# Two transformer layers on one core: feed-forward products in scaled fp16 halves, another order of the set-up, and second products in odd slots only

## The edit

- **fp16 parts.** Weights, router weights, tokens and hidden values are kept as two fp16 parts in place of two fp32r parts. To keep them in fp16's range they are scaled by powers of two: tokens by 2^11 (`X_SCALE`, in the copy out of PSUM), weights and hidden values by factors that VectorE derives from the weights' largest values (`weight_maxima` in four steps, `part_maxima`, `whole_maxima`, `all_scales`; TensorE transposes and spreads the maxima, two new bank turns "w" and "u" a layer). POOL multiplies the raw weights in place before splitting them; scales are taken back in `hidden`, `logit_rows` and `add_y`.
- **Buffers.** `h32` two, `hT` three, raw weights of a whole layer (two tiles of 8192 bytes a partition), `xraw` a tile of its own. A layer's weights come in two loads, in steps 0 and 12 (`W_AT`), and layer 0's are split two chunks a step in steps 6 to 9.
- **Slots.** In layer 0 pieces go into odd slots only, two each, three in slot 7; in the tail they come two slots after their chunk.
- **Set-up.** Keys of the first heads are projected, split, written and read back ahead of the queries (`FIRST_KEYS`, `first_keys_in`); the first read of query rows is in two parts, of which the first scores await the first (`stk_first`); wk, the context and the projection biases are loaded by ScalarE's queue; an Exp on four values loads ScalarE's table early; the first `parts` of queries waits for `rowany` alone; POOL makes the key rows, `spread` and `penT` first of all and the ones of `v_sb` in two halves later.

```diff
+    W_AT = (0, 12)
+    TOP, X_SCALE = 2.0**14, 2.0**11
+    def project_at(t, s):
+        if (t, s) == FIRST_KEYS:
+            return 0, 0, 1
+        for m in range(2):
+            r = at_step(t, PROJ + m)
+            if r is not None and s in (0, 4) and (r, m, s) != (0, 0, 4):
+                return r, m, s // 4
+        return None
...
+    FIRST_KEYS = (STATS, 4)
...
-                        u = first_slot(r, c) + 1
+                        u = first_slot(r, c) + 2
-                        while len(placed.get(u, ())) >= (0 if u % 32 in F_SLOTS else 1 if u % 2 == 0 else 2):
+                        while len(placed.get(u, ())) >= (0, 2, 0, 2, 0, 2, 0, 3)[u % 8]:
...
-        w1 = sb("w1", [P, 2, KT, FF], FR)
-        w2 = sb("w2", [P, 2, NC, D], FR)
+        w1 = sb("w1", [P, 2, KT, FF], F16)
+        w2 = sb("w2", [P, 2, NC, D], F16)
+        w1raw = sb("w1raw", [P, KT, FF], F32)
+        w2raw = sb("w2raw", [P, NC, D], F32)
-        h32 = sb("h32", [P, S], F32)
+        h32 = sb("h32", [P, 2, S], F32)
-        xnTf = sb("xnTf", [P, 2, 2, KT, S], FR)
-        hT = sb("hT", [P, 2, 2, S], FR)
+        xnTf = sb("xnTf", [P, 2, 2, KT, S], F16)
+        hT = sb("hT", [P, 3, 2, S], F16)
...
+            def load_w(l):
+                need(sp, wlo, 1 + 2 * NC, l)
+                sp.dma_start(w1raw[:, :, :], ins["w1"][l].rearrange("(k p) c -> p k c", p=P)).then_inc(w_ch, 16)
+                sp.dma_start(w2raw[:, :, :], ins["w2"][l].rearrange("(c p) d -> p c d", p=P)).then_inc(w_ch, 16)
...
+            def first_keys_in():
+                sp.wait_ge(img_w, 48)
+                for a in range(2):
+                    sp.dma_start(stack[64 * a:64 * a + QROWS, 4:8, :],
+                                 img[0, 1].rearrange("(t a) r c -> a r t c", a=2)[a]).then_inc(stk_first, 16)
...
+                        if (r, m) == (0, 0):
+                            rows_out(0, 1)
+                            first_keys_in()
                         rows_out(2 * r + m, 0)
...
+            def largest_turned(l):
+                pe.wait_ge(part, 3 * (l + 1))
+                bank = bank_of(("w", l))
+                pe.transpose(bank[0:4, 0:P], part_max[:, l, :], ident_sb[:, :]).then_inc(qfilled, 1)
+            def largest_spread(l):
+                emptied(("w", l))
+                bank = bank_of(("u", l))
+                pe.matmul(bank[:, 0:4], whole_max[:, :].to_broadcast([4, P]), ident_sb[0:4, 0:4],
+                          start=True, stop=True).then_inc(qfilled, 1)
...
-                need(act, hlo, n, n)
+                need(act, hlo, n - 1, n - 1)
...
+                    act.activation(h32[:, n % 2, :], ps[:, BANK["h", r, c], :], ACT.Gelu, bias=b1[:, 1, c:c + 1],
+                                   scale=down[:, 1, 0:1]).then_inc(kdrained, 1)
...
-                    need(act, yp, n - 1, n - 1)
-                    act.copy(hT[:, c % 2, 0, :], h32[:, :]).then_inc(hhi, 1)
+                    need(act, yp, n - 2, n - 2)
+                    act.activation(hT[:, n % 3, 0, :], h32[:, n % 2, :], ACT.Identity, scale=up[:, 1, 3:4]).then_inc(hhi, 1)
...
+            act.wait_ge(setup_g, 1)
+            act.activation(warm[:, :], half[:, :], ACT.Exp).then_inc(warmed, 1)
...
-                dve.tensor_tensor(hT[:, c % 2, 1, :], h32[:, :], hT[:, c % 2, 0, :].bitcast(F32),
-                                  ALU.subtract).then_inc(hlo, 1)
+                dve.scalar_tensor_tensor(hT[:, n % 3, 1, :], h32[:, n % 2, :], up[:, 1, 3:4], hT[:, n % 3, 0, :],
+                                         ALU.mult, ALU.subtract).then_inc(hlo, 1)
...
+            def weight_maxima(l, j):
+                dve.wait_ge(w_ch, 32 * (l + 1))
+                if l > 0 and j == 0:
+                    dve.wait_ge(part, 1)
+                raw = w1raw[:, j // 2, (j % 2) * (FF // 2):(j % 2 + 1) * (FF // 2)] if j < 4 else \
+                    w2raw[:, 2 * (j - 4):2 * (j - 3), :].rearrange("p c d -> p (c d)")
+                dve.tensor_reduce(piece_max[:, j // 4, j % 4:j % 4 + 1], raw, AX_X, ALU.max,
+                                  apply_absolute_value=True).then_inc(piece, 1)
...
+                    for l in range(2):
+                        if 1 <= t - W_AT[l] <= 4 and s in (3, 7):
+                            weight_maxima(l, 2 * (t - W_AT[l] - 1) + s // 4)
...
             def weight_halves(l, c):
...
+                pool.tensor_scalar(w1raw[:, :, cols], w1raw[:, :, cols], up[:, l, 0:1], None, ALU.mult).then_inc(upd, 1)
+                pool.tensor_scalar(w2raw[:, c, :], w2raw[:, c, :], up[:, l, 1:2], None, ALU.mult).then_inc(upd, 1)
...
             constants_first()
+            constants_second()
...
-                    if 2 <= t < 2 + NC and s == 3:
-                        weight_halves(0, t - 2)
+                    if W_AT[0] + 6 <= t < W_AT[0] + 6 + NC // 2 and s in (3, 7):
+                        weight_halves(0, 2 * (t - W_AT[0] - 6) + s // 4)
```

More of the change, by code:

```diff
@@ L151, in slot_turns @@
             yield ("x", r, s // 4), "act", 0
[L152 to L155, removed]
+        if project_at(t, s) is not None:
+            yield ("p", *project_at(t, s)), "act", 1
         r = ffn_at(t, F_TURN, -1)
@@ L169, in slot_turns @@
             yield ("n", r), "act", 0
+        if scales_at(t) is not None and s in (3, 5):
+            yield ("w" if s == 3 else "u", scales_at(t)), "dve", 0
         if 8 * t + s in F_AT:
@@ L417, in _ @@
             sp.dma_start(mraw, ins["maskT"].rearrange("(k p) q -> p k q", p=P)).then_inc(m_in, 16)
[L418 to L424, removed]
+            load_wq(0)
             load_bo(0)
@@ L441, in _ @@
                     r = at_step(t, PROJ + m + 1)
-                    if r is not None:
+                    if r is not None and (r, m) != (0, 0):
                         rows_out(2 * r + m, 1)
@@ L501, in query_scores @@
             def query_scores(g, qt, pair, masked):
-                if qt == 0 and pair == 0 and g % 2 == 0:
+                if qt == 0 and pair == 0 and g == 0:
+                    pe.wait_ge(stk_first, 64)
+                if qt == 0 and pair == 0 and (g == 1 or g % 2 == 0 and g > 0):
                     pe.wait_ge(stk[(g // 2) % 2], 32 * (g // 4 + 1))
@@ L663, in step @@
                         turn("x", "a", r, s // 4)
-                    for m in range(2):
-                        r = at_step(t, PROJ + m)
-                        if r is not None and s in (0, 4):
-                            project(r, m, s // 4)
+                    if project_at(t, s) is not None:
+                        project(*project_at(t, s))
                     r = ffn_at(t, F_TURN, -1)
@@ L683, in step @@
                         turn_penalties(r)
+                    if scales_at(t) is not None and s == 3:
+                        largest_turned(scales_at(t))
+                    if scales_at(t) is not None and s == 5:
+                        largest_spread(scales_at(t))
                     if 8 * t + s in F_AT:
@@ L691, in _ @@
             pe.wait_ge(setup_g, G_IDENT)
-            for t in range(T_FIRST, PROJ):
+            for t in range(T_FIRST, TURN):
                 step(t, False)
@@ L698, in _ @@
             last.then_inc(setup_p, 1)
-            pe.wait_ge(setup_v, 3)
+            for t in range(TURN, PROJ + 1):
+                step(t, False)
+            pe.wait_ge(setup_v, V_ROWANY)
             pe.matmul(ps_o[:, 0:1], onesf, kept[:, :], start=True, stop=True).then_inc(setup_p, 1)
-            for t in range(PROJ, 0):
+            for t in range(PROJ + 1, 0):
                 step(t, False)
             pe.wait_ge(setup_v, V_SETUP)
-            pe.wait_ge(setup_g, G_ROWS)
             kept_count = pe.value_load(kept_all[0:1, 0:1], min_val=0, max_val=S * S)
@@ L782, in logit_rows @@
                 need(act, qfilled, QF["t", r - 1] + 1 if r else 0, r)
-                act.activation(lgT, ps[0:NB, BANK["l", r], :], ACT.Identity, bias=rb[:, 0:1]).then_inc(kdrained, 1)
+                if r == 0:
+                    act.wait_ge(scaled, SCALED[0])
+                act.activation(lgT, ps[0:NB, BANK["l", r], :], ACT.Identity, bias=rb[:, 0:1],
+                               scale=down[0:NB, 0, 2:3]).then_inc(kdrained, 1)
             def penalty_rows(r):
@@ L803, in _ @@
                     u = 8 * t + s - 1
-                    for m in range(2):
-                        r = at_step(u // 8, PROJ + m)
-                        if r is not None and u % 8 in (0, 4):
-                            projected(r, m, u % 8 // 4)
+                    if project_at(u // 8, u % 8) is not None:
+                        projected(*project_at(u // 8, u % 8))
                     r = ffn_at(u // 8, F_TURN + 1, 0)
@@ new lines, in part_maxima @@
+            def part_maxima(l):
+                dve.wait_ge(piece, 8 * (l + 1))
+                dve.wait_ge(rw_in, 32)
+                dve.wait_ge(b1_in, 32)
+                dve.tensor_reduce(part_max[:, l, 0:2], piece_max[:, :, :], AX_X, ALU.max).then_inc(part, 1)
```

(24 more changed lines are left out.)

190 lines of the change are left out of this document (125 added, 65 removed).

## The program it belongs to

```python
x = x + L0_xattn(layernorm(x), ctx, ctx, mask, ...)
x = x + L0_ffn(layernorm(x), router_w, router_b, w1, b1, w2, b2)   # relu, 4 of 16 blocks
x = x + L1_xattn(layernorm(x), ctx, ctx, ...)
x = x + L1_ffn(layernorm(x), w1, b1, w2, b2)                       # gelu(x @ w1 + b1) @ w2 + b2
```

## Baseline

| | us |
|---|---|
| median of 3 runs | 1390.05 |
| lowest, highest | 1389.8, 1390.79 |
| the profiled execution, its own time | 1390.4 |
| its span, first to last instruction | 1388.3 |
| TensorE busy in the span | 1296.0 |

### Its profile

The page is one execution under the profiler, slowest core; times in us unless marked ns, Lnnn a source line. Parts: engine busy times, 40 slices in busy tenths (PEclk is TensorE's granted clock), DMA queues, the critical chain, the costliest instruction groups (busy, mean ns, idle before and its releaser), DMA issues. The chain is left out here.

```text
span 1388.3 us, 22400 instructions
## 1 busy us (share of the span) xinstructions
PE 1296.0 (93%) x7670; PEld 625.3 (45%) x7670; DVE 846.7 (61%) x1601; ACT 787.5 (57%) x1490; POOL 592.6 (43%) x707
## 2 busy tenths in 40 slices
PE   3799999999999999999999999999999999999998
PEld 1322335444454544445444444323233233888887
DVE  3887866465565655655565565678778784344442
ACT  1277675555545555555555555576767778444443
POOL 6454453635436454454534543334433203543440
PEclk8699999999999999999999999999999999999999
DMA  5454542322413224232141321435435331000000
GB/s 153 95 130 134 136 121 62 88 48 84 101 55 89 44 74 102 64 89 50 63 100 47 90 59 53 100 105 146 125 89 123 107 83 56 26 30 16 31 16 31
DMA packets 107251, 111.62 MB, mean 80 GB/s; under 512 B 19840, under 2 KB 86144, under 8 KB 107136
## 3 DMA queue, kind: packets, MB, share of 16 engines
q1 hardware_dynamic: 95872, 93.11, 26.9%
q10 hardware_dynamic: 11264, 17.05, 3.6%
HBM read 63.21 MB, written 46.66 MB: 79 GB/s over the span
## 5 line engine op out<-in xcount | busy, mean ns | idle before, releaser
L841 DVE TENSOR_REDUCE nmax<-ps 128x1 bf16<-128x512 f32 x1024 | 652.7, 687 | 388.0 <-PE ps L508 386.4
L721 ACT ACTIVATE probs<-ps 128x512 f32<-128x512 f32 x1024 | 551.5, 597 | 430.6 <-PE ps L523 428.9
L537 PE MATMUL ps_o<-probs,v_sb 128*32 128x512 f32 x2048 | 272.9, 604 | 10.1 <-ACT oraw L754 6.4
L640 PE MATMUL ps<-w,hT 128*128 128x256 f32 x1536 | 244.7, 293 | 15.1 <-DVE x_sb L894 6.7
L640 PEld LDWEIGHTS ps<-w,hT 128*128 128x128 f32 x1536 | 201.3, 188 | 94.0 <-issue 71.7
L508 PE MATMUL ps<-stack 48*128 48x512 f16 x1024 | 216.6, 384 | 21.7 <-DMA stack<-img 16.4
L622 PE MATMUL ps<-xnTf,w 128*128 128x512 f32 x768 | 207.9, 406 | 4.5 <-ACT probs L721 3.4
L523 PE MATMUL ps<-stack 49*128 49x512 f16 x1024 | 203.5, 386 | 4.6 <-ACT probs L721 3.8
L523 PEld LDWEIGHTS ps<-stack 49*128 49x128 f16 x1024 | 49.8, 93 | 315.7 <-issue 168.4
L622 PEld LDWEIGHTS ps<-xnTf,w 128*128 128x128 f32 x768 | 134.7, 188 | 50.8 <-issue 17.7
L773 ACT ACTIVATE h<-ps,b 128x512 f32<-128x512 f32 x128 | 88.3, 690 | 97.3 <-PE ps L622 77.0
(11 more groups left out here) (81 smaller groups left out, 1074.5 us busy)
## 6 DMA issues: line engine op xcount, KB each, us to landing
img<-qhl SPq DMA_DIRECT2D x192, 128.0 KB
stack<-img SPq DMA_DIRECT2D x64, 384.0 KB, 5.9
oscr<-oraw ACTq DMA_DIRECT2D x64, 256.0 KB, 3.9
cT<-in_ctx SPq DMA_DIRECT2D x16, 512.0 KB, 3.7
rbc<-rscr SPq DMA_DIRECT2D x32, 256.0 KB
num<-oscr SPq DMA_DIRECT2D x32, 256.0 KB
x_sb<-in_x SPq DMA_DIRECT2D x8, 512.0 KB, 4.7
wraw<-in_L_ffn_w SPq DMA_DIRECT2D x32, 128.0 KB, 3.6
```

Of the source, the lines that this page charges most:

```text
L537: last = pe.matmul(ps_o[32 * j:32 * (j + 1), :], v_sb[:, r % 2, kt * H + (g % TB) * G + j, :], probs[:, n % 3, j, :], start=(kt == 0), sto ...
L640: last = pe.matmul(ps_y[:, tt // 2, tt % 2, :], hT[:, c % 2, a, tt * P:(tt + 1) * P], w2[:, b, c, :], start=(c == 0 and m == 0 and tt % 2 ...
L721: act.activation(probs[:, e % 3, j, :], ps[:, BANK["e", g, kt, j], :], ACT.Exp, scale=1.0 / DH**0.5).then_inc(kdrained, 1)
L841: dve.tensor_reduce(nmax[:, g % 2, c:c + 1], ps[:, BANK["s", g, qt, pair, a], :], AX_X, ALU.max).then_inc(qdrained, 1)
```

## Measured

Change in run time: -3.0%.

The changed kernel takes 1348.22 us (1346.62 to 1349.61, 4 runs), the kernel before 1390.03 on the same chip: ratio 0.9697, 95% interval 0.9682 to 0.9713. The forecast was 1354, the range 1341 to 1376. The profiled execution is the fastest of the four.

The account below looks back on a forecast made before the run. TensorE was taken to bound layer 0's feed-forward stretch and the tail. Terms -14 (layer 0), -22 (tail), -6.5 (start) and +6 (early steps) gave -36.5 us against the profiled 1390.4, so 1354; range 1341 to 1376.

Parts of the forecast that it names:

- the pitches: TensorE's feed-forward products: fp16 takes 216 ns per first and 108 per second product, where fp32r takes 233 and 117.
- layer 0's products: Feed-forward beside attention: faster chunks and router products together save 14 us (0 to -16.5).
- the start: Set-up: keys first and queries waiting for the mask's row alone bring first scores to about 32; -6.5 us (-2 to -10).
- the early steps: Steps 0 to 5: waiting for layer 0's weight load +3, maxima and scales +3; together +6 us (0 to +14).
- the tail: Layer 1's feed-forward alone: faster products and two chunks of lag shorten 205.4 to 183.5 us, -22 (-6 to -24).
- the price of a chunk: Layer 0: a chunk of 6 first and 12 second products falls from 2.80 to 2.59 us; 64 x 0.21 = 13.4 us.
- it pays in full: Layer 0's feed-forward stretch and the tail: TensorE is nearly full there, so faster-streaming products shorten the time in full.
- Rival (c): Feed-forward products: fp16 streams no faster than fp32r, 233 and 117 stay; 1381 us, chance 0.06.
- Odd slots: Layer 0: moving four single pieces a run from even to odd slots changes 0 us (-2 to +2).
- (a): Tail: POOL's bias addition starts first and locks out VectorE's subtraction, 2.2 us in each of 7 runs; 1369, chance 0.10.
- (b): Layer 0: half its 14 us goes into waits for score maxima, early waits cost +8 more; 1369, chance 0.13.
- (d): Tail: Identity beside Gelu makes ScalarE load a table twice a chunk, 1.28 each; slower, 1427, chance 0.05.

Follow-up runs that it names:

- a: fp16 alone: the kernel before with feed-forward tiles as unscaled fp16 parts in place of fp32r parts, nothing else; 1348.83 us, ratio 0.9703.
- k: The changed kernel without maxima, scales and scaled forms, all else kept; 1336.04 us, ratio 0.9608.
- b: The kernel before with layer 0's second products in odd slots only, still in fp32r; 1390.55 us, ratio 1.0003.
- c: The changed kernel with layer 0's second products placed in the old slots again; 1348.0 us, ratio 0.9697.
- d: The changed kernel with the tail's second products one slot after their chunk, as before; 1353.32 us, ratio 0.9734.
- e: The changed kernel with VectorE emptying a finished run's sum ahead of the next chunk's subtraction; 1343.03 us, ratio 0.9662.
- f: The changed kernel with maxima, scales and weight halves one step later; 1350.51 us, ratio 0.9715.

## Review

### Why the prediction was right or wrong

The direction, the pitches and the lag held; the sum was short by 7 us (-36.5 against -43.6 of the profiled spans; 1354 against a median of 1348.22): layer 0's products by 8.2, the start by 1.2, the early steps by 0.4, and the tail went 2.6 the other way. That the sum came so near is in part luck, since in layer 0 and in the start two errors each work against one another.

**Layer 0's products: -14 forecast, -22.2 measured, outside the bound of -16.5.** The step that failed is the price of a chunk, 64 x 0.21: it takes a chunk for its pitch in a long chain, and the bound of -16.5 does so too. The step from score tiles to full products, 0.31, was looked at and did stay (310 ns in fp16). What I missed lies one piece later: about 0.1 us at the start of an fp32r group. The chain of the tail doesn't show it, because there one fp32r group follows another; the earlier trace rows did, with 1.67 for the six pieces beside layer 0, against 1.56 in the tail's timeline.

The time from each group's first start to the next group's, added up over the stretch, splits the 24.6 us of fp16 alone against before. First groups lose 12.8 (63 on record, 1506 to 1306 ns), 60 second groups of six 7.2, groups of three 9.1, spread products 0.7. Score products grow by 4.8, the rest by 0.3. Of these gains the pitch alone gives 63 x 6 x 0.016 + 60 x 6 x 0.008 + 76 x 3 x 0.008 = 10.8.

A second step failed the other way: "it pays in full". Of the 136 groups of three 76 gained 0.116 each. The other 60 gained nothing: 7 behind router products, and 53 between score tiles and a narrow product or a transpose (626 and 625 ns to it). In all 53, in both traces, that product starts 0.14 us after the end of ScalarE's exponential of the score tile ahead, whose bank must be empty first; the trace of fp16 alone names that exponential as the releaser in 52 of them. So TensorE, done 0.12 us sooner in fp16, only idles longer. One such place before, then one in fp16 alone (each ScalarE row holds two exponentials, of which the first ends 0.60 us after its start):

```profile
502.35 1.09 ACT L721 ACTIVATE probs<-ps 128x512 f32<-128x512 f32 x2 [1.74 <-PE ps L523]
...
502.46 0.62 PE L640 MATMUL ps<-w,hT 128*128 128x256 f32 x3
...
503.09 0.22 PE L544 MATMUL ps<-identb,nmax 128*16 128x128 bf16 x1
```

```profile
305.17 1.08 ACT L721 ACTIVATE probs<-ps 128x512 f32<-128x512 f32 x2 [1.13 <-PE ps L523]
...
305.29 0.50 PE L640 MATMUL ps<-w,hT 128*128 128x256 f16 x3
...
305.91 0.22 PE L544 MATMUL ps<-identb,nmax 128*16 128x128 bf16 x1
```

The 4.8 of the score products are in the main longer waits behind them: for POOL's hT (2.2 to 4.2), for VectorE's sum (2.1 to 3.6) and values (0 to 1.8). The router products, counted at 0.8, gained nothing (9.7 us in both traces). After the change 2.4 of the 24.6 are lost again: the 2.8 of k above, of which the prediction had put layer 1's maxima at 0.

**Pitches: 216 and 108 forecast, right** (216 and 109). Rival (c) fell with them: the pitch is the type's, as a alone shows. Its thought that the weight load matters had its place at the groups' starts.

**Odd slots: 0, right.** b moves layer 0's stretch by 0.45 us, c by 0.3.

**The tail: -22 forecast, -19.4 measured, mechanism right.** No wait for hT is left in after; in a, with lag one, and in d four waits with 3.7 and 4.2 us are. The products took 64 x 2.62 us, not 2.59, which is 2.2 more; the bubbles after the sum 6 x 1.22, not 7 x 1.0. I had the sum behind the subtraction in VectorE's queue and took that order as given; e shows that most of the bubble was this order.

**The start: -6.5 forecast, -7.7 measured, on the path forecast, with two sizes wrong.** Queries set it, as forecast, but their parts were ready at 23.4 instead of 21.5: x was normalised at 12.8, and the split then stood behind a memset of 1.80 on POOL. Their read-back took 2.8 us, from 27.97 to 30.74, instead of some 6, since the first scores await only its first part. Keys stayed off the path, though their activation waited until 14.48, idle for 8.36, for the biases, moved to ScalarE's queue: the issues had ended by 4.6 us, as forecast, but not the transfer. First scores came 1.3 earlier than forecast.

**New work in steps 0 to 5: +6 forecast, +5.6 measured.** VectorE's wait for the load was 3.35 (forecast 3), and k takes 7.0 off by leaving all of it out; step 1 alone lost 4.8. That POOL's halves cost nothing held only where they stood; f shows them one step from costing 5.

**Rivals.** (a) In the earlier trace rows the subtraction doesn't end with POOL's addition but 0.55 us later (1210.45 and 1209.90), which still fits a block. A subtraction still runs into POOL's addition, 2.31 us beside 2.35 in the row below, but two chunks of lag cover it, and no wait of TensorE names it. (b) fell as a time, since the stretch gained more than its term; its thought that the gain is not TensorE's alone holds in part, with ScalarE's exponentials in the place of the score maxima. (d) fell: the tail has one table load (L842, 1.28 us), as the Trainium skill's ScalarE: Activation LUTs (section on table sets) says of Identity.

```profile
1159.43 2.35 POOL L1195 TENSOR_TENSOR x_sb<-x_sb,b_b 128x1024 f32<-128x1024 f32 x1
...
1160.02 2.31 DVE L965 SCALAR_TENSOR_TENSOR hT<-h,up,hT 128x512 f16<-128x512 f32 x1 [1.52 <-ACT hT L847]
```

### What to carry to other kernels

The rate of a product read from a long chain says nothing of what a group costs to begin: read also the gap from its first piece to its second, where the groups stand among other work. A faster group pays only where the work behind it waits for nothing else, however full the engine is. A part that costs nothing where it is (the halves on POOL) is free by its slot, not by itself, and an order in a queue that looks given, as the sum behind the subtraction, is worth one run with the two lines swapped.

### What was not expected of the hardware

An fp32r weight tile of 128x128 loads in 188 ns, an fp16 one in 98, for products of 512 and of 256 columns, and behind score tiles and transposes about 0.1 us more is paid at an fp32r group's start, full height ahead or half. The mask's 128x2048 operation on VectorE (L924 before, L1056 after) took 3.28 us where a POOL memset of 3.51 ran beside it, and 0.98 where POOL ran a cast and a subtraction; no run changes that alone.
